# A first stage with one blanking transfer, an index worked out ahead of the sums, float32r sums and one-hots from two engines, and an attention stage with a third bank for turns

## The chip, the cores and the metric

The kernel runs on one core of a Trainium2 chip. The metric is the device time of one execution in microseconds (us), the median of the runs shown.

## The reference, cut to what matters

A graph has 1250 nodes with 512 features and 40000 edges (`src`, `dst`, and 96 + 32 + 4 attributes each). Four layers follow one another, each added to x and normalized:

```python
agg = jax.ops.segment_sum(edge_attr_96, edge_index[1], num_segments=1250)   # layer 0, before its MLP
...                                        # layer 1: messages over edges; layer 2: means over edges
for l in range(2):                         # layer 3: attention over the edges
    scores = jnp.einsum('ehd,ehd->eh', q[tgt], k[srcidx])
    m = jax.ops.segment_max(scores, tgt, num_segments=n)
    p = jnp.exp(scores - m[tgt])
    s = jax.ops.segment_sum(p, tgt, num_segments=n)
    agg = jax.ops.segment_sum((p / (s[tgt] + 1e-16))[:, :, None] * v[srcidx], tgt, num_segments=n)
```

## The kernel before, in words

The program is a row of stages (blocks); all engines meet at the end of each. Two are touched.

**The first stage (`sort_edges`)** sorts the edges by tile of 128 nodes and writes each as a record of 40 floats into `records` in HBM, and sums the 96 attributes by `dst`. The edges lie as 125 partitions x 320; a chunk is 16 columns (2000 edges), and there are 20 chunks, with four buffers (slots) for what is loaded and two for what is split.
- SP loads for each chunk the 96 attributes (`features`, L225), the 32 (L229, 128 bytes an edge) and the 4 (L230, 16 bytes an edge) into `stage`; from chunk 4 on it waits until the chunk that used the slot has been scattered.
- VectorE first works out where each edge goes: `tile_i` and its casts (L368 to L375), `member` and `rank` (L377, L380), then, from the totals that TensorE adds up over the partitions (L291, L292), the offsets and at last `slot_i` (L406) and `group_tile` (L411). Then comes `fill` for each chunk: `add_keys` (L340 to L344, completes the records in `stage` and gives them free for scattering) and `use_features` (L349 to L364).
- `use_features` and ScalarE's `split` cut the float32 attributes into three bfloat16 parts (L314, L356, L316, L358), and VectorE makes 16 one-hot rows a chunk, `other_hot`, 125 x 1280 bfloat16 (L364). TensorE multiplies them (L300): 16 columns x 3 parts x pieces of 512, 512 and 256, which is 144 matmuls a chunk. The features of chunks 0 and 1 are used in the middle of the index work.
- GpSimd scatters (L280): 16 indirect DMAs a chunk, 320 in all, each of 125 records. It starts once `blanked` says that all groups that will not be filled whole are written with blanks: SP does this after its first four chunks' loads, by one transfer for the last 9 groups (L236) and ten for the last group of each tile, at addresses that depend on the index (L243).

The stage ends when the last scatter has been issued and the engines meet; the next stage (`count_edges`, GpSimd's L479 first) reads the records.

**Attention (`attention`, called once a layer)** goes over 10 tiles x 4 pairs of heads. For a pair TensorE computes the scores against all 1280 nodes (`score`, L1885, 5 PSUM banks 0 to 4), VectorE adds the mask and takes the minimum (L1973), ScalarE takes the exponential of each head (L1936, `raised`), TensorE turns the 20 blocks of 128 x 128 (`turn`, L1900) into banks 5 and 6, four blocks at a time, ScalarE copies each bank out into `pt` (L1947, `turned_out`), TensorE multiplies by the values (`mix`, L1914, into `ps_o`, columns 0 to 127 of bank 7) and VectorE writes the result (L1979, `written`). TensorE's order is score of the next pair, turn, mix; ScalarE's is the copies of this pair, then the exponentials of the next. With two banks a turn waits for the copy of the turn two before it.

Of the kernel before, what the change touches and what calls it, by code (L numbers as in the profile page):

```python
# [34 lines left out]
FULL = -(-EDGES // GROUP)  # L35
# [3 lines left out]
CHUNK = 16  # L39
EA96, EA32, EA4 = 96, 32, 4  # L40
# [101 lines left out]
def sort_edges(k):  # L142
# [3 lines left out]
    with ExitStack() as ctx:  # L146
# [21 lines left out]
        last_group = sb("last_group", [EP, TILES], I32)  # L168
# [9 lines left out]
        parts = [sb(f"attr_parts{b}", [EP, 3, CHUNK, EA96], BF16) for b in range(2)]  # L178
        other_c = [sb(f"other_c{b}", [EP, CHUNK]) for b in range(2)]
        rest = sb("attr_rest", [EP, CHUNK, EA96])  # L180
        hot = [sb(f"other_hot{f}", [EP, COLS], BF16) for f in range(CHUNK)]
# [7 lines left out]
        blanked, last_known = k.sem("blanked"), k.sem("last_known")  # L189
# [6 lines left out]
        hot_ready, hot_used, sums_out = k.sem("hot_ready"), k.sem("hot_used"), k.sem("sums_out")  # L196
        ps_before, ps_every = k.psum[0:EP, 0, 0:TILES], k.psum[0:EP, 1, 0:TILES]
# [13 lines left out]
        with nc.Block() as block:  # L211
            @block.sync
            def _(sp):
# [6 lines left out]
                def fetch(n):  # L220
                    b, at = n.slot, bass.ds(n.g * CHUNK, CHUNK)
                    if n.reaches(SLOTS):

                        sp.wait_ge(split_dve, 2 * (n.g - SLOTS + 1))
# [7 lines left out]
                def write_blanks():  # L232

                    empty = blank[:].rearrange("p t c -> p (t c)")
                    sp.wait_ge(blank_ready, 1)
                    sp.dma_start(k.records[FULL * GROUP:, :].rearrange("(g p t) c -> p g (t c)", p=P, t=SUB),  # L236
                                 empty[:, None, :].broadcast_to([P, GROUPS - FULL, SUB * REC])).then_inc(blanked, 16)
                    sp.wait_ge(last_known, 1)
                    for b in range(TILES):
                        group = sp.value_load(last_group[0:1, b:b + 1], min_val=0, max_val=GROUPS - 1)  # L240

                        sp.wait_ge(blanked, 16 * (b + 1))
                        sp.dma_start(k.records[bass.ds(group * GROUP, GROUP), :].rearrange("(p t) c -> p (t c)", p=P),  # L243
                                     empty).then_inc(blanked, 16)

                def fetch_and_blank(n):
                    fetch(n)
                    if n.fixed and n.g == SLOTS - 1:
                        write_blanks()

                over_chunks(sp, fetch_and_blank)

            @block.gpsimd
            def _(pool):
# [32 lines left out]
            def _(pe):  # L287
# [6 lines left out]
                def add_up(n):  # L294
                    pe.wait_ge(split_dve, 2 * n.g + 2)
                    for f in range(CHUNK):
                        pe.wait_ge(hot_ready, n.g * CHUNK + f + 1)
                        for j in range(3):
                            for c0, cw in CHUNKS:
                                mm = nc.tensor.matmul(ps_sums[:, c0:c0 + cw], parts[n.two][:, j, f], hot[f][:, c0:c0 + cw],  # L300
                                                      start=n.fixed and n.g == 0 and f == 0 and j == 0,
                                                      stop=n.fixed and n.g == chunks - 1 and f == CHUNK - 1 and j == 2)
                        mm.then_inc(hot_used, 1)

                over_chunks(pe, add_up, sum_totals)

            @block.scalar
            def _(act):
                def split(n):
# [5 lines left out]
                    act.wait_ge(split_dve, 2 * n.g + 1)  # L315
                    nc.scalar.activation(parts[n.two][:, 1], rest[:], ACT.Copy).then_inc(split_act, 1)  # L316

                over_chunks(act, split)
# [4 lines left out]
            def _(dve):  # L323
# [22 lines left out]
                def use_features(n):  # L346
# [5 lines left out]
                    dve.wait_ge(split_act, 2 * n.g + 1)  # L352
                    if n.reaches(1):

                        dve.wait_ge(split_dve, 2 * n.g)
# [4 lines left out]
                    for f in range(CHUNK):  # L360
                        if n.reaches(1):

                            dve.wait_ge(hot_used, (n.g - 1) * CHUNK + f + 1)
                        v.tensor_scalar(hot[f][:], k.node[0:EP, :], other[:, f:f + 1], None,  # L364
# [7 lines left out]
                use_features(Turn(0, 0, SLOTS, chunks))  # L372
# [10 lines left out]
                use_features(Turn(0, 1, SLOTS, chunks))  # L383

# [9 lines left out]

                v.tensor_scalar(last_group[:], grp_end[:], -1.0, 0.0, ALU.add, ALU.max).then_inc(last_known, 1)
# [12 lines left out]
                st.done(v.tensor_scalar(group_tile[:], group_no[:], grp_start[:, 1:2], None, ALU.is_ge))  # L408
                st.settle()
                for b in range(2, TILES):  # L410
# [1771 lines left out]
```

## Time and profile before

| what | us |
|---|---|
| three runs, median (lowest to highest) | 4397.59 (4393.01 to 4402.19) |
| the profiled execution, its own time | 4401.06 |
| its span in the trace | 4398.9 |
| first stage, to GpSimd's next instruction | 0 to 629.7 |
| attention of layer 0, and of layer 1 | 3370 to 3699, and 3916 to 4246 |

The profile gives busy time by engine (PE is TensorE, PEld its weight loads, DVE VectorE, ACT ScalarE, POOL GpSimd, SP SyncE). Over the span PE is busy 85%, DVE 55%, ACT 41% and POOL 45%, but each of the two stages has its own order, so they are read by their timelines: start and length in us, engine and line, names, number, and in brackets how long the engine had been idle and what released it. "issue" is time in which nothing that the profile shows was waited for.

### The profile page before, as it was taken

To read this page: it belongs to the slowest core of one execution; us is meant where nothing else is said; L and a number is where in the kernel's file an instruction comes from. 1 tells how busy PE (TensorE), PEld (TensorE's weight loads), DVE (VectorE), ACT (ScalarE), POOL (GpSimd) and SP (SyncE) were. 2 spreads that over 40 slices of the span, in tenths; PEclk is the share of its full clock that TensorE was granted. 3 is DMA by queue.
4 is the path that set the end of the run, shared out by engine and by line. 5 is a ranking of instruction groups with operands and counts; after the bars stand their busy time and mean duration, and the time that the engine had idled before them with its cause. 6 is when DMAs were issued, how large, how long until landed. Compare 5 with 4: busy or idle time off the path is not lost. (4 is left out here: it accounts for less than half of the span.)

```text
span 4398.9 us, 65605 instructions
## 1 busy us (share of the span) xinstructions
PE 3744.3 (85%) x19500; PEld 2473.2 (56%) x19523; DVE 2399.2 (55%) x4277; ACT 1787.7 (41%) x3519; POOL 1967.7 (45%) x1967
## 2 busy tenths in 40 slices
PE   7999926659983899996999999994979998799984
PEld 4666612225532577774777777772445776357762
DVE  6444417861024599995888888874331344224345
ACT  1111017751001355554666666651112664126641
POOL 1888889970000466666999999950000000000001
PEclk9999969999996799998999999997999999899997
DMA  3222222010001466786555555533100100000000
GB/s 89 52 51 51 44 56 67 22 75 0 0 0 31 138 199 197 198 179 172 157 160 158 159 159 158 158 91 131 61 0 28 38 24 1 20 18 19 24 1 24
DMA packets 296551, 352.91 MB, mean 80 GB/s; under 512 B 127045, under 2 KB 234689, under 8 KB 296170
## 3 DMA queue, kind: packets, MB, share of 16 engines
q0 software_dynamic: 60928, 168.30, 14.7%
q1 hardware_dynamic: 217846, 164.89, 13.1%
q10 hardware_dynamic: 17652, 18.05, 1.2%
q8 instruction: 78, 1.28, 0.1%
q14 instruction: 47, 0.39, 0.0%
HBM read 299.49 MB, written 51.28 MB: 80 GB/s over the span
## 5 line engine op out<-in xcount | busy, mean ns | idle before, releaser
L300 PE MATMUL psum<-other_hot,attr_parts 125*96 125x512 bf16 (+1 forms) x2880 | 524.6, 345 | 44.6 <-DVE other_hot L364 44.6
L280 POOL DMA_INDIRECT records<-stage,index x320 | 441.5, 1380 | 179.8 <-issue 179.8
L1504 PEld LDWEIGHTS psum<-message,scaled 128*128 128x128 f32 x2112 | 402.4, 191 | 205.1 <-issue 169.0
L1504 PE MATMUL psum<-message,scaled 128*128 128x256 f32 x2112 | 514.1, 380 | 0.0
L1467 POOL TENSOR_SCALAR mhot<-lane,rec_m 128x128 bf16<-128x128 f16 x352 | 466.9, 1327 | 12.4
L300 PEld LDWEIGHTS psum<-other_hot,attr_parts 125*96 125x96 bf16 x2880 | 341.9, 124 | 226.4 <-DVE attr_parts L358 32.0
L1536 ACT ACTIVATE scaled<-mhot,rec_m 128x128 f32<-128x128 bf16 x1408 | 445.1, 390 | 2.1 <-POOL mhot L1467 2.1
L1457 POOL DMA_INDIRECT xsrc<-xs_d,rec_m x352 | 363.1, 1032 | 107.1 <-issue 63.1
L1168 POOL DMA_INDIRECT source<-p_d,rec_h x352 | 333.6, 948 | 168.1 <-issue 82.7
L539 PE MATMUL psum<-other_wide,key_hot 128*128 128x512 bf16 (+1 forms) x1034 | 207.4, 348 | 193.0 <-POOL key_hot L499 191.7
L1502 PE MATMUL psum<-message,scaled 128*128 128x512 f32 x704 | 360.2, 593 | 0.0
L1525 ACT ACTIVATE left<-psum 128x512 f32<-128x512 f32 x352 | 210.1, 597 | 325.3 <-PE psum L1489 325.3
L1973 DVE CUSTOM_DVE_ANT_0 s<-psum,near_by 128x1280 f32<-128x1280 f32 x160 | 232.2, 1489 | 187.9 <-PE psum L1885 177.6
L1569 DVE TENSOR_TENSOR message<-weights,xsrc 128x768 f32<-128x768 f32 x352 | 334.1, 949 | 0.0
L1862 POOL COPY q<-qt 128x512 f32 (+1 forms) x20 | 12.1, 609 | 671.9 <-POOLq L611 669.2
L1489 PE MATMUL psum<-mix,stack 128*128 128x512 f32 x704 | 286.8, 489 | 30.2 <-DMA stack<-stack_d 19.5
L1563 DVE TENSOR_TENSOR weights<-left,psum 128x512 f32<-128x512 f32 x352 | 241.5, 686 | 125.0 <-ACT left L1525 96.9
L1947 ACT ACTIVATE pt<-psum 128x512 f32<-128x512 f32 x400 | 221.5, 595 | 203.5 <-PE psum L1900 203.5
L1853 POOL COPY sums<-summed 128x8 f32 (+1 forms) x20 | 3.8, 190 | 626.9 <-ACT s L1936 626.9
L499 POOL TENSOR_SCALAR key_hot<-lane,record 128x128 bf16<-128x128 f16 x352 | 273.6, 791 | 0.0
L539 PEld LDWEIGHTS psum<-other_wide,key_hot 128*128 128x128 bf16 x1056 | 97.2, 99 | 303.2 <-issue 113.7
L1900 PE MATMUL psum<-ident,s 128*128 128x128 f32 x1600 | 231.9, 284 | 39.8 <-ACT pt L1947 37.7
(282 smaller groups left out, 6466.4 us busy)
## 6 DMA issues: line engine op xcount, KB each, us to landing
stack<-stack_d SPq DMA_DIRECT2D x352, 128.0 KB, 3.6
stack_d<-parts SPq DMA_DIRECT2D x176, 128.0 KB
features<-in_edge_attr SPq DMA_DIRECT2D x20, 750.0 KB
near_by<-by_target_d SPq DMA_DIRECT2D x20, 640.0 KB, 4.0
w<-in_L_gnn_W SPq DMA_DIRECT2D x4, 2048.0 KB
record<-records SPq DMA_DIRECT2D x88, 80.0 KB, 1.8
rec_h<-records SPq DMA_DIRECT2D x88, 80.0 KB
rec_m<-records SPq DMA_DIRECT2D x88, 80.0 KB, 2.7
```

The lines of the kernel that those rows point to most:

```text
L280: nc.gpsimd.indirect_dma_start(k.records[:, :], bass.IndirectOffsetOnAxis(ap=index[b][:, f:f + 1], axis=0), stage[b][:, f, :], None).then_ ...
L300: mm = nc.tensor.matmul(ps_sums[:, c0:c0 + cw], parts[n.two][:, j, f], hot[f][:, c0:c0 + cw], start=n.fixed and n.g == 0 and f == 0 and j ...
L499: last = nc.gpsimd.tensor_scalar(key_hot[n.two][:, t], k.lane[:], record[n.slot][:, t, C_KEY:C_KEY + 1], None, ALU.is_equal)
L539: last = nc.tensor.matmul(ps[n.two][:, c, 0:cw], key_hot[n.two][:, t], other_hot[t][:, c0:c0 + cw], start=t == 0, stop=t == SUB - 1)
L1168: nc.gpsimd.indirect_dma_start(source[n.slot][:, t, :], None, k.p1_d[:, :], bass.IndirectOffsetOnAxis(ap=record[n.slot][:, t, C_OTHER:C_OT ...
L1457: nc.gpsimd.indirect_dma_start(source[n.slot][:, t, :], None, k.xs_d[:, :], bass.IndirectOffsetOnAxis(ap=record[n.slot][:, t, C_OTHER:C_OT ...
L1467: nc.gpsimd.tensor_scalar(hot[n.two][:, t], k.lane[:], record[n.slot][:, t, C_KEY:C_KEY + 1], None, ALU.is_equal).then_inc(hot_ready, 1)
L1489: last = nc.tensor.matmul(ps[t % 2].rearrange("p q u -> p (q u)"), stack[n.slot][:, t // 2, kind, (t % 2) * P:(t % 2 + 1) * P].bitcast(F32 ...
L1502: nc.tensor.matmul(by_kind, scaled[t][:, 0], message[t][:, 0:4], start=t == 0, stop=False)
L1504: last = nc.tensor.matmul(by_kind[:, 0:2 + m:1 + m], scaled[t][:, 1 + m], message[t][:, 4 + m:8:3 - m], start=False, stop=t == SUB - 1 and ...
L1536: last = nc.scalar.activation(scaled[t][:, m], hot[n.two][:, t], ACT.Copy, scale=record[n.slot][:, t, SH + m:SH + m + 1])
L1569: v.tensor_tensor(mt[:, 1:7].rearrange("p (q m) u -> p q m u", q=2), wt[:, 2:4].unsqueeze(2).broadcast_to([P, 2, 3, P]), x1.unsqueeze(1).b ...
```

## The change

In the first stage (1) SP's eleven blanking transfers become one, on ScalarE's queue as its first instruction, over all 88 groups (7.2 MB in rows of 640 bytes); the scatters wait for it alone. (2) The index is worked out with nothing between; both early uses of features are gone, every chunk's follows its `add_keys`, and `group_tile` is worked out after chunk 0. (3) The attributes are split into two float32r parts (ScalarE's copy and what VectorE subtracts), so that there are 96 matmuls a chunk. (4) The one-hots are float32r, in 8 buffers where there were 16; VectorE makes 11 of 16, ScalarE 5, in two steps (the distance, then one minus it, cut at zero). In attention (5) the 20 blocks are turned in six goes of 4, 4, 3, 4, 4 and 1 blocks into banks 5, 6, 7, 5, 6 and 5; the three in bank 7 lie over `ps_o`, so they wait for `written` of the pair before, and the mix waits for their copy; the last block is turned between the mixes of columns 6 and 7.

```diff
+HOTS = 8
+ACT_HOTS = tuple(range(2, CHUNK, 3))
...
-        parts = [sb(f"attr_parts{b}", [EP, 3, CHUNK, EA96], BF16) for b in range(2)]
+        parts = [sb(f"attr_parts{b}", [EP, 2, CHUNK, EA96], F32R) for b in range(2)]
-        hot = [sb(f"other_hot{f}", [EP, COLS], BF16) for f in range(CHUNK)]
+        hot = [sb(f"other_hot{f}", [EP, COLS], F32R) for f in range(HOTS)]
+        apart = sb("apart", [EP, COLS], F16)
...
-                over_chunks(sp, fetch_and_blank)
+                over_chunks(sp, fetch)
...
-                    pool.wait_ge(blanked, 16 * (TILES + 1))
+                    pool.wait_ge(blanked, 16)
...
+                act.wait_ge(blank_ready, 1)
+                act.dma_start(k.records.rearrange("(g p t) c -> p g (t c)", p=P, t=SUB),
+                              blank[:].rearrange("p t c -> p (t c)")[:, None, :].broadcast_to([P, GROUPS, SUB * REC])
+                              ).then_inc(blanked, 16)
+                def hots(n):
+                    act.wait_ge(picked, n.g + 1)
+                    for i, f in enumerate(ACT_HOTS):
...
+                        nc.scalar.activation(apart[:], k.node[0:EP, :], ACT.Abs, bias=other_c[n.two][:, f:f + 1],
+                                             scale=-1.0).then_inc(apart_ready, 1)
...
+                            act.wait_ge(hot_used, n.g * CHUNK + f - HOTS + 1)
+                        nc.scalar.activation(hot[f % HOTS][:], apart[:], ACT.Relu, bias=k.ones[0:EP, 0:1], scale=-1.0
+                                             ).then_inc(act_hot_ready, 1)
...
-                    v.tensor_tensor(rest[:], wide[n.slot][:], part[:, 0], ALU.subtract).then_inc(split_dve, 1)
-                    dve.wait_ge(split_act, 2 * n.g + 2)
-                    v.tensor_tensor(part[:, 2], rest[:], part[:, 1], ALU.subtract).then_inc(split_dve, 1)
+                    v.tensor_tensor(part[:, 1], wide[n.slot][:], part[:, 0].bitcast(F32), ALU.subtract
+                                    ).then_inc(split_dve, 1)
...
+        turns = ((0, 4, 0, -1), (4, 4, 1, -2), (8, 3, 2, None), (11, 4, 0, 0), (15, 4, 1, 1), (19, 1, 0, 3))
-        ps_t = [k.psum[:, 5 + b] for b in range(2)]
+        ps_t = [k.psum[:, 5], k.psum[:, 6], k.psum[:, 7]]
...
+                        if before is None:
+                            pe.wait_ge(written, e)
+                        else:
+                            pe.wait_ge(turned_out, e * loads_a_pair + before + 1)
...
+                    pe.wait_ge(turned_out, e * loads_a_pair + max(l, 2) + 1)
...
-                        turn(*pair(0))
-                        mix(*pair(0))
+                        for l in range(loads_a_pair - 1):
+                            turn(*pair(0), l)
+                        for c in range(TILES):
+                            if c == TILES - 3:
+                                turn(*pair(0), loads_a_pair - 1)
+                            mix(*pair(0), c)
```

On VectorE, at the start of the first stage, before:

```order
L370 CAST other_f<-other_i 125x320
L349 COPY other_c<-other_f 125x16
L356 TENSOR_TENSOR attr_rest<-features,attr_parts 125x1536
L358 TENSOR_TENSOR attr_parts<-attr_rest,attr_parts 125x1536
L364 TENSOR_SCALAR other_hot<-node,other_c 125x1280 x16
L373 CAST tile_f<-tile_i 125x320
```

and in the changed kernel, from the same cast to the end of the first chunk (a few lines of index work left out in the middle):

```order
L377 CAST other_f<-other_i 125x320
L379 CAST tile_f<-tile_i 125x320 [waits sorting]
...
L408 TENSOR_SCALAR slot_i<-slot_f 125x320 [waits sorting]
L351 MEMSET stage 125x16x2 [waits record_features_in0,sorting]
L352 COPY index<-slot_i 125x16
L353 COPY stage<-other_i 125x16
L355 COPY stage<-local 125x16
L360 COPY other_c<-other_f 125x16
L364 TENSOR_TENSOR attr_parts<-features,attr_parts 125x1536 [waits split_act,features_in0]
L371 TENSOR_SCALAR other_hot<-node,other_c 125x1280 [waits picked]
```

The features of chunk 0 moved from ahead of the index to behind the scatter's data, and those of chunk 1 with them.

On TensorE, one pair of attention, between the last score (L1885) and the next, before:

```order
L1900 MATMUL psum<-ident,s_11 128x128 [waits turned_out,raised]
L1900 MATMUL psum<-ident,s_11 128x128 x3
L1900 MATMUL psum<-ident,s_11 128x128 [waits turned_out]
L1900 MATMUL psum<-ident,s_11 128x128 x3
L1900 MATMUL psum<-ident,s_11 128x128 [waits turned_out]
L1900 MATMUL psum<-ident,s_11 128x128 x3
...
L1914 MATMUL psum<-pt,vr 64x128 [waits turned_out,written]
L1914 MATMUL psum<-pt,vr 64x128 x3
```

and in the changed kernel:

```order
L1914 MATMUL psum<-ident,s_11 128x128 [waits turned_out]
L1914 MATMUL psum<-ident,s_11 128x128 x3
L1914 MATMUL psum<-ident,s_11 128x128 [waits written]
L1914 MATMUL psum<-ident,s_11 128x128 x2
L1914 MATMUL psum<-ident,s_11 128x128 [waits turned_out]
L1914 MATMUL psum<-ident,s_11 128x128 x3
...
L1925 MATMUL psum<-pt,vr 64x128
L1914 MATMUL psum<-ident,s_11 128x128 [waits turned_out]
L1925 MATMUL psum<-pt,vr 64x128 [waits turned_out]
```

The third go of turns waits for `written` where it waited for a copy, and a single block stands among the mixes.

## Rows read from the trace of the kernel before

**Rows 1.** Timeline, start of the first stage, VectorE, SP and the first scatter.

```profile
13.11 0.33 DVE L368 TENSOR_SCALAR tile_i<-key_i 125x320 int32<-125x320 int32 x1 [7.73 <-DMA other_i<-in_dst]
...
13.94 0.17 DVE L349 COPY other_c<-other_f 125x16 f32<-125x16 f32 x1
...
32.97 0.33 DVE L373 CAST tile_f<-tile_i 125x320 f32<-125x320 int32 x1
...
43.51 0.17 DVE L382 COPY total<-rank 125x10 f32<-125x10 f32 x1
...
56.05 0.16 DVE L386 TENSOR_SCALAR cnt_i<-psum 125x10 int32<-125x10 f32 x1
...
67.76 0.33 DVE L406 TENSOR_SCALAR slot_i<-slot_f 125x320 int32<-125x320 f32 x1
...
68.91 16.37 SPq L243 DMA_DIRECT2D records<-blank  x10
...
87.75 1.42 POOL L280 DMA_INDIRECT records<-stage,index  x1 [82.63 <-issue]
```

**Rows 2.** GpSimd's line of scatters: durations in ns, least, median and most.

```profile
L280 POOL DMA_INDIRECT records<-stage,index x320: 1182/1187/2722, 87.7 to 625.3; - x160
```

**Rows 3.** Timeline, first GpSimd instruction of the next stage.

```profile
629.68 10.76 POOL L479 MEMSET counts<- 128x12800 f32 x1 [3.23 <-POOLq L211]
```

**Rows 4.** Timeline of one chunk in the middle of the first stage.

```profile
262.41 1.76 DVE L356 TENSOR_TENSOR attr_rest<-features,attr_parts 125x1536 f32<-125x1536 f32 x1
262.62 2.61 POOL L280 DMA_INDIRECT records<-stage,index  x1 [0.30 <-issue]
...
267.39 8.17 DVE L364 TENSOR_SCALAR other_hot<-node,other_c 125x1280 bf16<-125x1280 f16 x16
...
269.06 1.71 POOL L280 DMA_INDIRECT records<-stage,index  x1 [0.30 <-issue]
```

**Rows 5.** Timeline, TensorE's matmuls of the last chunk.

```profile
543.35 26.13 PE L300 MATMUL psum<-other_hot,attr_parts 125*96 125x512 bf16 x144 [1.26 <-DVE other_hot L364]
```

**Rows 6.** Timeline of TensorE elsewhere: float32r matmuls (L1489), then float32 (L1502).

```profile
2499.91 0.81 PE L1489 MATMUL psum<-mix,stack 128*128 128x512 f32 x2
2500.57 1.02 PE L1502 MATMUL psum<-message,scaled 128*128 128x512 f32 x2
2501.42 0.38 PE L1504 MATMUL psum<-message,scaled 128*128 128x256 f32 x1
```

**Rows 7.** Timeline, a cast of 320 elements into float32 on VectorE.

```profile
13.35 0.32 DVE L369 CAST key_f<-key_i 125x320 f32<-125x320 int32 x1
```

**Rows 8.** DMA issues of the first stage: the larger blanking transfer, us to landing last.

```profile
records<-blank SPq DMA_DIRECT2D x1, 720.0 KB, 7.0
```

**Rows 9.** Window while it moves: clock, DMA share and GB/s are last.

```profile
65.00:68.00 3.00, 3.00 (x18) 1.95 (x17) 2.96 (x2) 0.00 (x0) 0.00 (x0) 1.00 0.86 245
```

**Rows 10.** Timeline of one pair in attention, without weight loads.

```profile
3961.73 1.09 PE L1900 MATMUL psum<-ident,s 128*128 128x128 f32 x8
...
3962.48 1.08 ACT L1947 ACTIVATE pt<-psum 128x512 f32<-128x512 f32 x2 [2.05 <-PE psum L1900]
...
3963.13 1.14 PE L1900 MATMUL psum<-ident,s 128*128 128x128 f32 x8 [0.31 <-ACT pt L1947]
...
3964.47 0.66 PE L1900 MATMUL psum<-ident,s 128*128 128x128 f32 x4 [0.20 <-ACT pt L1947]
...
3965.06 2.40 PE L1914 MATMUL psum<-pt,vr 128*64 128x128 f32 x40
3965.17 0.60 ACT L1947 ACTIVATE pt<-psum 128x512 f32<-128x512 f32 x1 [0.26 <-PE psum L1900]
3965.66 1.35 ACT L1936 ACTIVATE s<-s,low 128x1280 f32<-128x1280 f32 x1
...
3967.40 2.42 PE L1885 MATMUL psum<-kt,q 64*128 64x512 f32 x12
...
3968.26 0.19 ACT L1936 ACTIVATION_READ_ACCUMULATOR s<-s,low 128x1 f32 x1
...
3969.74 0.33 PE L1900 MATMUL psum<-ident,s 128*128 128x128 f32 x1
```

More of the change, by code:

```diff
@@ L34 @@
 GROUPS += -GROUPS % SLOTS
-FULL = -(-EDGES // GROUP)
 EP = 125
@@ L39 @@
 CHUNK = 16
+HOTS = 8
+ACT_HOTS = tuple(range(2, CHUNK, 3))
+DVE_HOTS = tuple(f for f in range(CHUNK) if f not in ACT_HOTS)
 EA96, EA32, EA4 = 96, 32, 4
@@ L294, in add_up @@
                 def add_up(n):
[L295 removed]
+                    pe.wait_ge(split_dve, n.g + 1)
                     for f in range(CHUNK):
[L297 to L298 removed]
+                        if f in ACT_HOTS:
+                            pe.wait_ge(act_hot_ready, n.g * len(ACT_HOTS) + ACT_HOTS.index(f) + 1)
+                        else:
+                            pe.wait_ge(hot_ready, n.g * len(DVE_HOTS) + DVE_HOTS.index(f) + 1)
+                        for j in range(2):
                             for c0, cw in CHUNKS:
[L300 removed]
+                                mm = nc.tensor.matmul(ps_sums[:, c0:c0 + cw], parts[n.two][:, j, f], hot[f % HOTS][:, c0:c0 + cw],
                                                       start=n.fixed and n.g == 0 and f == 0 and j == 0,
[L302 removed]
+                                                      stop=n.fixed and n.g == chunks - 1 and f == CHUNK - 1 and j == 1)
                         mm.then_inc(hot_used, 1)
[L305 removed]
+                sum_totals()
+                over_chunks(pe, add_up)
             @block.scalar
@@ L1904, in mix @@
-                def mix(n, j):
-                    e = (tiles0 + n.g) * pairs_a_tile + j
-                    if n.reaches(1) or j >= 1:
-                        pe.wait_ge(written, e)
-                    for c in range(TILES):
-                        if c % 2 == 0:
-                            pe.wait_ge(turned_out, e * loads_a_pair + c // 2 + 1)
-                        for hh in range(2):
-                            h0 = (2 * j + hh) * DH
-                            last = nc.tensor.matmul(ps_o[hh * DH:hh * DH + DH], vr[:, c, h0:h0 + DH], pt[:, c, hh],
-                                                    start=c == 0, stop=c == TILES - 1)
-                    last.then_inc(mixed, 1)
+                    b0, blocks, bank, before = turns[l]
@@ new lines, in turn @@
+                    if l == 0:
+                        pe.wait_ge(raised, 2 * e + 2)
+                    if n.reaches(1) or j >= 1:
+                        if before is None:
+                            pe.wait_ge(written, e)
+                        else:
+                            pe.wait_ge(turned_out, e * loads_a_pair + before + 1)
+                    elif before is not None and before >= 0:
+                        pe.wait_ge(turned_out, e * loads_a_pair + before + 1)
+                    for i in range(blocks):
+                        c0 = (b0 + i) // 2 * P
+                        last = nc.tensor.transpose(ps_t[bank][:, i * P:(i + 1) * P],
+                                                   s[j % 2][(b0 + i) % 2][:, c0:c0 + P], k.ident[:])
@@ new lines, in turn, with mix @@
+                    last.then_inc(turned, 1)
+                def mix(n, j, c):
+                    e = (tiles0 + n.g) * pairs_a_tile + j
+                    l = next(l for l, turn in enumerate(turns) if turn[0] + turn[1] > 2 * c + 1)
+                    pe.wait_ge(turned_out, e * loads_a_pair + max(l, 2) + 1)
+                    for hh in range(2):
+                        h0 = (2 * j + hh) * DH
+                        last = nc.tensor.matmul(ps_o[hh * DH:hh * DH + DH], vr[:, c, h0:h0 + DH], pt[:, c, hh],
+                                                start=c == 0, stop=c == TILES - 1)
+                    if c == TILES - 1:
+                        last.then_inc(mixed, 1)
@@ L1941, in turn @@
                     e = (tiles0 + n.g) * pairs_a_tile + j
-                    for l in range(loads_a_pair):
+                    for l, (b0, blocks, bank, _) in enumerate(turns):
                         if l == 0 and (n.reaches(1) or j >= 1):
```

86 lines of the change are left out of this document (32 added, 54 removed).

## The prediction, made before the changed kernel was run

> **What bounds the kernel now.** The chain of waits covers only the last few microseconds, so I read each of the two stages where it stands: first the timeline of its start, then the line that is busy without a gap, then one repetition.
>
> In the first stage GpSimd's scatters set the end. The first starts at 87.75 us [rows 1]; the line's last starts at 625.3 and takes 1.19, so it ends at about 626.5, and the next stage follows at 629.68 after 3.23 us idle [rows 2, 3]. Between scatters stand 0.30 us of issue [rows 4], so an undisturbed one costs 1.187 + 0.30 = 1.49 us and 320 cost 477. They took 538.7, so 61 are lost to something. [Rows 4] show to what: a scatter that starts 0.2 us after a subtraction on VectorE takes 2.61 (1.42 more), and during the one-hots one takes 1.71 (0.52 more). The last three chunks have no VectorE work beside them, so the 61 us belong to about 17 chunks, 3.6 each: 1.4 for the subtraction and 2.2 for the one-hots. TensorE's last chunk begins at 543.35 and takes 26.13 [rows 5]: it is nearly as slow as the scatters (27.5 a chunk) but is done 57 us before them. Its work is not on the path.
>
> In attention TensorE is the bound. In [rows 10] it turns from 3961.73, mixes from 3965.06, scores from 3967.40 and turns again at 3969.74: 8.01 us a pair, 80 pairs. A float32 matmul of 512 columns follows the next after 0.427 us (0.85 for two, [rows 6]), so a block of 128 columns costs 0.107 and 20 of them 2.15 of the 3.33 us of turning. The rest, about 1.1, are two stops for ScalarE's copies (shown as 0.31 and 0.20, since a matmul's listed length hides the start of the stop) and the restarts behind them. ScalarE's own loop (first copy 0.75 us after the turn begins, exponentials 3965.66 to 3968.45) ends 1.3 us before the next turn.
>
> **The first stage: when the scatters start.** They need the index, chunk 0's records and the blanks.
> - Index: `slot_i` ends at 68.09. Chunk 0's features go (13.94 to 32.97, 19.0 us), and chunk 1's (43.68 to 56.05, less about 1.0 for the totals' way over TensorE, which stays: 11.4). 68.1 - 19.0 - 11.4 = 37.7 [rows 1]. With the blanks moving from about 4 us on, the edge ends that come at 13.11 come later. The large transfer shares with x until about 10 us; no row shows how, and I put 4 us, between 0 and 10: 41.7.
> - Blanks: 88 groups are 7.2 MB. At the 245 GB/s of a window in which 9 groups move [rows 9] they take 29, so 33 us if alone. Taken instead by the 720 KB that landed 7.0 us after issue [rows 8], 7040 KB take 68: 72. They are not alone: x and chunk 0's loads share the transfer engines, and chunk 0's records in turn wait for their 4000 small pieces between the blanks' rows. I take 54.5 for the first scatter, nearer the low end, since most of the 7.0 us is latency and a queue's rest. Bounds: 44 (the index) and 78. ScalarE's queue stands still while the large transfer is issued; its first split is then late, but VectorE needs it only once the index is done. So the start gains 87.75 - 54.5 = 33 us (10 to 44).
>
> **How fast they then go.** Per chunk one subtraction goes and one stays. The second subtraction's scatters were not seen to be long, so I leave 1.4. The one-hots are now 4-byte. No row has this form; below it costs the 0.51 of now (8.17/16, [rows 4]). A 320-element cast into float32 takes 0.32 and 16 elements take 0.17 [rows 1, 7]: 0.49 ns an element, so 1280 take 0.63 + 0.16 = 0.79 us. At the subtraction's 1.76 per 1536 [rows 4] they would take 1.47, the upper bound. I take 0.79, a row of one tensor input like this. Eleven take 8.7 us where sixteen took 8.2: the same blocking, 2.2 to 2.3, a little less because half of them wait for TensorE to free one of 8 buffers and come one by one. I take 2.1, so 3.5 a chunk. But chunks 0 to 2, formerly ahead of the scatters, now run beside them: 20 x 3.5 = 70, and 477 + 70 = 547. Bounds: 2.4 a chunk (48) and, with one-hots at 1.47, 1.4 + 2.2 x 16.2/8.2 = 5.7 (114).
> The last scatter ends at 54.5 + 547 = 601.5 in place of 626.5: **25 us gained**.
>
> **What hides under the scatters.** TensorE: 16 x 2 x 1280 = 40960 columns a chunk. At 26.13 us for 61440 [rows 5] that is 17.4; at the float32r pair of [rows 6] (two of 512 columns from 2499.91 to 2500.57, 0.33 each with the start of the first in it) it is 26.4. I take 17.4 to 20, since that start does not recur. ScalarE: 10 steps at the 1.35 of a 1280-element row [rows 10] and one split of 1.5: 15. VectorE: 1.8 + 8.7 + about 1.5 of copies: 12. They take turns on 8 buffers, so a chunk may take 20, under the 27.4 of the scatters. These edits cost nothing while that holds; for each us that a chunk goes over 27.4, 20 are lost. `group_tile`, moved behind chunk 0 (3.3 us), delays the staging of chunk 1 to about 78, where GpSimd wants it at 81: the least cover of all, and 1 us late costs 1 us once. SP loses its eleven issues, so chunk 4's loads are only asked for earlier; GpSimd's queue keeps its order.
>
> **Attention.** From the first turn at 0: the three free goes of 4, 4 and 3 blocks end at 1.25 without a stop. The copies start at 0.75, 1.25 and 1.75 (0.50 apart, [rows 10]: two in 1.08) and end at 1.35, 1.84 and 2.24. Go 4 needs the first (1.40), go 5 the second (1.89): 0.15 and 0.05 of waiting where 1.1 were. Go 5 ends at 2.35; mixes start at 2.45 and run 0.214 each (2.34 for ten with the change to scores). After seven (4.0) comes the single block with a change of kind before and behind it, 0.35 in all; its copy runs from 4.48 to 4.76, column 9 waits for it to 4.81 and ends at 5.2. With 2.34 for the scores the pair takes 7.5. ScalarE's loop: the exponentials start behind the last copy at 4.66, take 2.79 and end at 7.45, and the turn can follow at 7.52. So both loops meet at about 7.53, where 8.01 were: 0.47 x 80 = **37.6 us gained**, between 20 (0.25: another stop for the last copy) and 52 (0.65: ScalarE's loop not felt).
>
> **Sum.** 25 + 38 = 63 us off the profiled execution's 4401.1 is 4338. That execution is 3.5 us above the median of the three runs, so the forecast for a median is **4335 us**. Nothing between the stages changes.
>
> **Rivals.**
> 1. *Longer one-hots hold the scatters up* (0.12). A scatter that met a one-hot waited 0.52, the length of one [rows 4]. If each of six a chunk waits for a whole one of 0.79, that is 4.8 + 1.4 = 6.2 a chunk, 124 in all: the last scatter ends at 656, 29 late, and the kernel takes 4397.6 + 29 - 38 = 4389. For: the wait then equals a one-hot. Against: 1.49 us between scatters may miss where 0.79 falls, and only half come in a row. The Trainium skill's "SBUF — State Buffer", SBUF: two separate sides, has VectorE and GpSimd share one port pair under an exclusive lock held for the whole instruction; the 2.61 us scatter, 0.2 us behind the start of a 1.76 us subtraction, agrees. Its "VectorE: DVE Perf Modes", perf-mode tier table, gives a 4-byte tensor_scalar two elements a cycle where a 2-byte one has four; by it a chunk's one-hots hold the lock 1.38 times as long (an estimate from that page: 11 x 1280/2 against 16 x 1280/4 cycles), which makes 3.0 of the 2.2, 4.4 a chunk, 88 in all and 4353 for the kernel.
> 2. *The blanks are slow* (0.10): the first scatter at 78, a gain of 10 less 9: 4359.
> 3. *Float32r is as slow as float32* (0.05, the other side): L1502 takes 0.427 for 512 columns [rows 6], so a chunk takes 34.2; TensorE bounds the stage, 57 + 684 = 741 in place of 626.5: +115 - 38 = 4475. It decides from 27.4 us a chunk. Against: the float32r pair just ahead of it is faster.
> 4. *Attention gains nothing* (0.07): the copies and exponentials form a loop of 8: 4373.
> The forecast has 0.66.
>
> **Range and chances.** The likeliest case alone spans 4310 to 4360. To hold 8 in 10 the range takes in rivals 2 and 4: 4306 to 4376; above it lie rivals 1 and 3. A change under 0.2% (8.8 us) can't be told from none. Rival 1 at 4389 is at that edge; slower 0.06, the same 0.04, faster 0.90.
>
> **What would show it.** The first scatter near 54, the last near 602; scatters beside one-hots of 0.8 us at most 1.9 us; one-hots of VectorE 0.8, of ScalarE 2 x 1.36; float32r matmuls about 0.18 apart on average; 7.5 us between results of attention. A first scatter past 70, 6 us lost a chunk, TensorE chunks over 27 or a pair of 8 would each prove its step wrong.

## The result, and the profile after

The changed kernel takes **4327.37 us** (median of 4 runs, 4320.04 to 4328.09), where the kernel before took 4399.89 (4 runs, 4393.01 to 4403.44). The ratio is 0.9833, with a 95% interval of 0.9816 to 0.985. The forecast was 4335, 8 us above the measured time. The profiled span went from 4398.9 to 4325.1 us, 73.8 less, and three places make it up:

| place | before, us | after, us | gained | forecast |
|---|---|---|---|---|
| first scatter starts | 87.75 | 46.79 | 41.0 | 33 |
| first scatter to the last one's end | 538.7 | 544.8 | -6.1 | -8 |
| first stage in all (start of the next one) | 629.68 | 594.79 | 34.9 | 25 |
| attention, 80 pairs, write to write | 7.948 | 7.565 | 31 | 37.6 |
| unchanged stages between and behind | | | 8 | 0 |

The last line is the rest, 73.8 - 34.9 - 31. In the fourteen traces of this study, which all share these stages, the way from the first stage's end to attention's first scores lies between 2730.7 and 2743.3 us. It took 2741.4 us before and 2736.3 after, so 5 of the 8 us lie there, and they are within what the traces differ by.

The start of the first stage, in the timeline of the changed kernel (start, duration, engine, line, operation, and what ended the idle time), answers to [rows 1]:

```profile
3.25 0.44 ACTq L305 DMA_DIRECT2D records<-blank  x1
...
9.15 23.16 SPq L232 DMA_DIRECT2D stage<-in_edge_attr  x1
15.75 0.33 DVE L375 TENSOR_SCALAR tile_i<-key_i 125x320 int32<-125x320 int32 x1 [10.35 <-DMA other_i<-in_dst]
...
40.00 0.33 DVE L408 TENSOR_SCALAR slot_i<-slot_f 125x320 int32<-125x320 f32 x1
...
45.35 0.09 DVE L351 MEMSET stage<- 125x32 f32 x1 [5.02 <-DMA stage<-in_edge_attr]
...
46.79 1.91 POOL L263 DMA_INDIRECT records<-stage,index  x1 [41.65 <-issue]
```

The page's list of DMA issues has the large transfer (the last figure is us from issue to landing), where [rows 8] had the one of 720 KB:

```profile
records<-blank ACTq DMA_DIRECT2D x1, 7040.0 KB, 40.8
```

Three things come together between 40 and 47 us. The index is there at 40.3. The blanks land at 3.25 + 40.8 = 44.05. Chunk 0's records come 1.3 us behind them: VectorE waits for that DMA until 45.35 (L351). So the last of the three is the small pieces of `stage`. SP takes 23.16 us over issuing them while the blanks move, where it took 14.09 in the kernel before.

GpSimd's scatters as one line (least, median and most in ns, first and last start), and their end and the next stage in GpSimd's timeline, answer to [rows 2, 3]:

```profile
L263 POOL DMA_INDIRECT records<-stage,index x320: 1182/1191/2783, 46.8 to 590.4; - x160
```

```profile
590.45 1.19 POOL L263 DMA_INDIRECT records<-stage,index  x1 [0.30 <-issue]
594.79 10.76 POOL L483 MEMSET counts<- 128x12800 f32 x1 [3.15 <-POOLq L213]
```

A chunk in the middle answers to [rows 4]:

```profile
306.37 1.19 POOL L263 DMA_INDIRECT records<-stage,index  x1 [0.31 <-issue]
...
312.22 1.76 DVE L364 TENSOR_TENSOR attr_parts<-features,attr_parts 125x1536 fp32r<-125x1536 f32 x1
...
312.34 2.78 POOL L263 DMA_INDIRECT records<-stage,index  x1 [0.30 <-issue]
...
313.89 6.33 DVE L371 TENSOR_SCALAR other_hot<-node,other_c 125x1280 fp32r<-125x1280 f16 x7
...
315.43 1.45 POOL L263 DMA_INDIRECT records<-stage,index  x1 [0.30 <-issue]
```

A scatter alone takes 1.19 us. Beside VectorE's run of seven one-hots (6.33 / 7 = 0.90 each) it takes 1.45. The stage's lines on the page (busy us, mean ns, idle time before them and what ended it) say what TensorE and the two makers of one-hots do:

```profile
L263 POOL DMA_INDIRECT records<-stage,index x320 | 447.6, 1399 | 138.9 <-issue 138.9
L286 PE MATMUL psum<-other_hot,attr_parts 125*96 125x512 f32 (+1 forms) x1920 | 401.6, 373 | 96.7 <-DVE other_hot L371 96.7
...
L371 DVE TENSOR_SCALAR other_hot<-node,other_c 125x1280 fp32r<-125x1280 f16 x220 | 198.7, 936 | 86.5 <-PE psum L286 84.5
```

The matmuls are busy 401.6 us in 20 chunks, 20.1 a chunk, and the last of them starts at 526.4, 65 us before the scatters end. The float32r sums are hidden, as forecast.

One pair of attention answers to [rows 10], in TensorE's and ScalarE's rows of the timeline:

```profile
3932.02 2.48 PE L1914 MATMUL psum<-ident,s 128*128 128x128 f32 x19
...
3932.70 2.45 ACT L1963 ACTIVATE pt<-psum 128x512 f32<-128x512 f32 x5 [0.82 <-PE psum L1914]
...
3934.43 1.75 PE L1925 MATMUL psum<-pt,vr 128*64 128x128 f32 x28
...
3936.11 0.33 PE L1914 MATMUL psum<-ident,s 128*128 128x128 f32 x1
3936.37 0.88 PE L1925 MATMUL psum<-pt,vr 128*64 128x128 f32 x12
...
3937.18 2.42 PE L1893 MATMUL psum<-kt,q 64*128 64x512 f32 x12
...
3939.57 1.67 PE L1914 MATMUL psum<-ident,s 128*128 128x128 f32 x12
```

The nineteen blocks turn in 2.41 us with no stop inside (8, 8 and 4 blocks with two stops took 3.33 in [rows 10]), and the single block stands inside the mixes. From turn to turn this pair takes 7.55 us.

### The profile page after: what moved, and what is told of

The parts are those of the page before. It is cut to its first block and busy times, and to the rows that moved or that the text cites. A ratio compares the mean times of both kernels' runs of the same rounds, so it can differ in the third digit from the quotient of the medians.

```text
span 4325.1 us, 63919 instructions
## 1 busy us (share of the span) xinstructions
PE 3623.6 (84%) x18562; PEld 2428.6 (56%) x18563; DVE 2398.9 (55%) x4156; ACT 2025.0 (47%) x3779; POOL 1977.5 (46%) x1967
## 5 line engine op out<-in xcount | busy, mean ns | idle before, releaser
L263 POOL DMA_INDIRECT records<-stage,index x320 | 447.6, 1399 | 138.9 <-issue 138.9
L286 PE MATMUL psum<-other_hot,attr_parts 125*96 125x512 f32 (+1 forms) x1920 | 401.6, 373 | 96.7 <-DVE other_hot L371 96.7
L286 PEld LDWEIGHTS psum<-other_hot,attr_parts 125*96 125x96 f32 x1920 | 299.7, 172 | 198.3 <-DVE other_hot L371 53.9
L1963 ACT ACTIVATE pt<-psum 128x512 f32<-128x512 f32 (+1 forms) x480 | 218.2, 531 | 178.0 <-PE psum L1914 177.9
L371 DVE TENSOR_SCALAR other_hot<-node,other_c 125x1280 fp32r<-125x1280 f16 x220 | 198.7, 936 | 86.5 <-PE psum L286 84.5
## 6 DMA issues: line engine op xcount, KB each, us to landing
records<-blank ACTq DMA_DIRECT2D x1, 7040.0 KB, 40.8
```

The source lines that it names most:

```text
L263: nc.gpsimd.indirect_dma_start(k.records[:, :], bass.IndirectOffsetOnAxis(ap=index[b][:, f:f + 1], axis=0), stage[b][:, f, :], None).then_ ...
```

## The experiments

Each run changes one thing, in the kernel before or in the changed one. Times are medians. The ratios are to runs of the kernel before on the same chip (4400.4 to 4401.4 us).

**The two halves apart.** The first run is the kernel before with the changed attention, which the diff shows; the second is the changed kernel with this diff reversed.

```diff
-        pairs_a_tile, loads_a_pair = HEADS // 2, 2 * TILES // 4
+        turns = ((0, 4, 0, -1), (4, 4, 1, -2), (8, 3, 2, None), (11, 4, 0, 0), (15, 4, 1, 1), (19, 1, 0, 3))
+        loads_a_pair = len(turns)
...
```

> The kernel before with the changed attention alone. Theory (the two stages add up, attention gives 15 us a layer because a pair takes 7.56 us in place of 7.95): about 31 us faster than before, 4369. Rival (the first stage's timing carries over into attention, or attention gives the 37.6 us of the prediction): 38 us or more, 4362 or less.

> The changed first stage with the attention of before. Theory: 35 to 41 us faster than before, 4359 to 4365, first scatter at 46.7 and last ending near 591. The rival is that some of the gain came from later stages that the shorter first stage moved: then 41 or more here and the later stages again shorter by 5 us.

Measured: 4366.19 us (ratio 0.9922, 0.9905 to 0.9938) with the attention alone, 4361.81 (0.9914, 0.9898 to 0.9931) with the first stage alone. They gain 34.2 and 38.6 us, 72.8 together, where both at once gain 72.5. Each gain is known to about 7 us, so the halves add up as far as these runs can tell. The 34.2 us of attention alone lie between its two expectations (31 and 38). Its pairs decide for the first: 7.59 us on average, 0.36 x 80 = 29 us less than before. With the first stage alone the first scatter starts at 46.75 and the last ends at 588.9, close to what was expected.

**The blanks alone, then the blanks and the index.** Both start from the kernel before and keep its three bf16 parts, 144 matmuls a chunk, and its sixteen one-hots on VectorE. The first takes only the one large transfer; the second also works the index out before any features are used.

```diff
-                over_chunks(sp, fetch_and_blank)
+                over_chunks(sp, fetch)
...
+                act.wait_ge(blank_ready, 1)
+                act.dma_start(k.records.rearrange("(g p t) c -> p g (t c)", p=P, t=SUB), ...)
...
 # second run only
-                use_features(Turn(0, 0, SLOTS, chunks))
...
-                use_features(Turn(0, 1, SLOTS, chunks))
...
+                over_chunks(dve, fill, place_groups)
```

> The kernel before, with its eleven blanking transfers replaced by the one on ScalarE's queue, and nothing else. Theory (the index, at 68.1 before and some 3 to 10 us later beside the large transfer, then sets the start): first scatter at 72 to 80, the scatters as slow as before, 8 to 15 us faster. Rival (the blanks were all that held the scatters): first scatter under 55, over 30 us faster.

> The kernel before with the one blanking transfer and the index ahead of all features, but still three bfloat16 parts, 144 matmuls and 16 one-hots a chunk, all on VectorE. Theory (float32r and ScalarE's share only keep TensorE and VectorE under the scatters, which could go on without): the first scatter at 47 as in the changed kernel; TensorE needs 26.1 a chunk, under the 27.4 of the scatters, but it starts late and works at its limit, so the stage ends by 600, 30 us or more faster than before. Rival (with the sums as before TensorE falls behind and sets the end: 48 + 20 x 26.1 + waits = 575 to 600 for its last chunk and VectorE is late with the records): one-hots wait for TensorE, scatters for records, gain under 20 us.

Measured: 4395.93 us (0.9988, 0.9979 to 0.9998) and 4364.45 (0.9919, 0.9902 to 0.9935). The timeline of the run with the blanks alone:

```profile
66.41 0.16 DVE L371 TENSOR_SCALAR cnt_i<-psum 125x10 int32<-125x10 f32 x1
...
78.14 0.33 DVE L391 TENSOR_SCALAR slot_i<-slot_f 125x320 int32<-125x320 f32 x1
...
83.13 2.40 POOL L261 DMA_INDIRECT records<-stage,index  x1 [77.99 <-issue]
```

Both expectations for the blanks alone were too high (8 to 15 us, and over 30). The blanks were waited for in the kernel before, but without them the index is the next to be waited for. It also comes later: `cnt_i` stands at 66.41 where it stood at 56.05 [rows 1], because chunks 0 and 1 still go first and their features now come behind the blanks. So the scatter starts 4.7 us after the index's end where it was 19.7, but the index is 10 us later. Of the 4.6 us that the first scatter gains, the scatters lose most again: they take 542.5 us from first to last, where they took 538.7, and the next stage starts at 628.81, 0.9 us earlier than before. The rest of the 4.5 us between the medians doesn't come from this stage, by its trace. With the index ahead as well, the first scatter starts at 46.8, and the first stage has nearly all its gain: the next stage starts at 597.2, 2.4 us behind the full change. The first of its two expectations held.

That run also shows a scatter beside lone 0.55 us one-hots, since TensorE with 144 matmuls is as slow as the scatters and hands the buffers back one at a time:

```profile
301.00 0.55 DVE L350 TENSOR_SCALAR other_hot<-node,other_c 125x1280 bf16<-125x1280 f16 x1 [1.07 <-PE psum L281]
301.30 1.32 POOL L261 DMA_INDIRECT records<-stage,index  x1 [0.30 <-issue]
```

GpSimd and VectorE run in step, one scatter and one one-hot every 1.62 us, and each one-hot costs its scatter 0.13 us.

**How many one-hots ScalarE makes.** The changed kernel gives it columns 2, 5, 8, 11 and 14 of 16. These runs give it none (its call that makes them is left out), seven, and every second one.

```diff
-ACT_HOTS = tuple(range(2, CHUNK, 3))
+ACT_HOTS = ()                            # none
+ACT_HOTS = (1, 3, 6, 8, 10, 13, 15)      # seven
+ACT_HOTS = tuple(range(1, CHUNK, 2))[:8] # eight
```

> The changed kernel with all 16 float32r one-hots of a chunk on VectorE, none on ScalarE. Theory (each of VectorE's one-hots costs GpSimd about 0.18 us, as 2.0 us for eleven in a steady chunk of 27.3 us): chunks of 28.2, the last scatter about 18 us later than in the changed kernel, 4345. Rival (one-hots cost nothing once they come one by one after TensorE): within 5 us of the changed kernel's 4327. Second rival (the prediction's first: each scatter waits for a whole one): 30 us or more slower than the changed kernel.

> The changed kernel with 7 of 16 one-hots on ScalarE (columns 1, 3, 6, 8, 10, 13, 15) and 9 on VectorE. Theory: ScalarE needs 7 x 2.9 + 1.5 = 22 us a chunk, under 27, and GpSimd loses 2 x 0.18 less a chunk: 5 to 7 us faster than the changed kernel, 4321. Rival (ScalarE's slower chunks let VectorE's one-hots and copies drift over more scatters): no gain.

> The changed kernel with every second one-hot on ScalarE, 8 of 16. Theory: ScalarE needs 8 x 2.9 + 1.5 = 24.7 us a chunk, still under the scatters' 27 in the middle, but over them in the first chunks, where the records of the next chunk wait for it: between 4320 and 4330. Rival (ScalarE becomes the bound, with its waits over 27 a chunk): the stage ends 5 to 20 us later than in the changed kernel.

Measured: none 4331.28 us (0.9842, 0.9826 to 0.9857), seven 4318.06 (0.981, 0.9796 to 0.9823), eight 4306.56 (0.9784, 0.9769 to 0.9799). Going from none to five is worth 4 us, where 18 were expected, from five to seven 9, where 5 to 7 were, and from five to eight 21, where at most 7 were. That is no fixed price for a one-hot: something else than their number differed.

**The same numbers, placed side by side.** To tell number from order, ScalarE gets eight, five and six columns at the end of a chunk, VectorE the ones before them; a fourth run gives it ten.

```diff
-ACT_HOTS = tuple(range(2, CHUNK, 3))
+ACT_HOTS = tuple(range(8, CHUNK))        # eight in a block
+ACT_HOTS = tuple(range(11, CHUNK))       # five in a block
+ACT_HOTS = tuple(range(10, CHUNK))       # six in a block
+ACT_HOTS = tuple(f for f in range(CHUNK) if f % 3 != 2)[:10]  # ten
```

> Columns 8 to 15 of a chunk come from ScalarE, columns 0 to 7 from VectorE: as many on each engine as in the run with every second column (4306.6 us), but side by side. If only the number of one-hots on VectorE counts, the time is that run's, 4302 to 4312 us, and a scatter is 1.33 us on average. If it counts that VectorE's one-hots do not follow on one another's heels, the eight in a row cost what the runs of the changed kernel cost, and the time goes back by 10 to 20 us, to 4317 to 4330, with chunks of scatters over 27 us.

> Columns 11 to 15 come from ScalarE, the eleven before them from VectorE in a row. If only the number counts, the time is the changed kernel's, 4322 to 4332 us. If what counts is that one-hots follow on one another's heels, it is that of the run with all on VectorE or above, 4330 to 4345 us.

> Two of each three columns (10 of 16) come from ScalarE. If fewer one-hots on VectorE go on paying, scatters fall towards 24.5 us a chunk and the time towards 4295 us. If ScalarE is now the limit, its chunk is 10 x 2.73 + 1.47 = 28.8 us, 20 of them are 576 us behind a first one at about 46, the last scatter ends near 625 us and the time is about 4360 us.

> Columns 10 to 15 come from ScalarE and the ten before them from VectorE in a row. In the run with five of them in a block a scatter beside two VectorE one-hots without a gap took 1.46 us against 1.19 alone, so a one-hot costs the scatters 0.14 us there; one fewer in each chunk is worth 20 x 0.14 = 2.8 us: about 4304 us, 4298 to 4311. A rival is that ScalarE's loop (6 x 2.73 + 1.47 = 17.9 us and the waits of a chunk), which held up the sums in the run with eight in a block, is too slow here too: then the sums end behind the last scatter, and the time is 4315 us or more.

Measured (six in a block was tried after the other three were known): eight in a block 4332.97 us (0.9846, 0.9829 to 0.9862), five in a block **4307.19** (0.9785, 0.9769 to 0.9802), six in a block 4307.38 (0.9785, 0.9772 to 0.9798), ten 4369.88 (0.9932, 0.9915 to 0.9948).

Five in a block is the opposite of what I expected. VectorE's one-hots follow on one another's heels, as many as in the changed kernel, and the time falls by 20 us. The lines of scatters, first of that run, then with eight in a block, in the window from 0 to 660 us (busy us, mean ns, idle):

```profile
L263 POOL DMA_INDIRECT records<-stage,index x320 | 426.6, 1333 | 139.0 <-issue 138.7 <-DVE stage L355 0.3
```

```profile
L263 POOL DMA_INDIRECT records<-stage,index x320 | 419.5, 1311 | 151.2 <-issue 136.9 <-DVE stage L355 14.4
```

(With six in a block the mean is 1324.) The mean of 1333 ns against 1399 in the changed kernel is 320 x 0.066 = 21 us, all of the gain. Added up scatter by scatter, what is lost beside one-hots falls from 46.7 to 28.7 us (18 us), and what is lost beside the subtractions from 21.1 to 18.0 (3 us). The timeline of the run with five in a block, from one chunk's features to the next's one-hots:

```profile
299.36 8.89 DVE L371 TENSOR_SCALAR other_hot<-node,other_c 125x1280 fp32r<-125x1280 f16 x10
300.10 1.45 POOL L263 DMA_INDIRECT records<-stage,index  x1 [0.31 <-issue]
301.86 1.46 POOL L263 DMA_INDIRECT records<-stage,index  x1 [0.30 <-issue]
...
318.46 1.76 DVE L364 TENSOR_TENSOR attr_parts<-features,attr_parts 125x1536 fp32r<-125x1536 f32 x1 [9.84 <-ACT attr_parts L301]
...
319.36 2.00 POOL L263 DMA_INDIRECT records<-stage,index  x1 [0.30 <-issue]
320.14 9.69 DVE L371 TENSOR_SCALAR other_hot<-node,other_c 125x1280 fp32r<-125x1280 f16 x11
```

With a scatter every 1.76 us, exactly two one-hots of 0.89 go by for each, and it takes 0.27 longer: 0.135 us for one. Now the changed kernel, where after the first seven or eight TensorE frees buffers one by one (chunk 1, timeline):

```profile
72.74 0.89 DVE L371 TENSOR_SCALAR other_hot<-node,other_c 125x1280 fp32r<-125x1280 f16 x1 [0.28 <-PE psum L286]
73.11 1.58 POOL L263 DMA_INDIRECT records<-stage,index  x1 [0.30 <-issue]
74.99 1.30 POOL L263 DMA_INDIRECT records<-stage,index  x1 [0.30 <-issue]
75.06 0.89 DVE L371 TENSOR_SCALAR other_hot<-node,other_c 125x1280 fp32r<-125x1280 f16 x1 [1.44 <-PE psum L286]
76.22 0.89 DVE L371 TENSOR_SCALAR other_hot<-node,other_c 125x1280 fp32r<-125x1280 f16 x1 [0.27 <-PE psum L286]
76.60 1.57 POOL L263 DMA_INDIRECT records<-stage,index  x1 [0.30 <-issue]
78.47 1.31 POOL L263 DMA_INDIRECT records<-stage,index  x1 [0.30 <-issue]
78.55 0.89 DVE L371 TENSOR_SCALAR other_hot<-node,other_c 125x1280 fp32r<-125x1280 f16 x1 [1.44 <-PE psum L286]
```

These four scatters lose 0.39, 0.11, 0.38 and 0.12 us to four one-hots: 0.25 each, nearly twice as much. Each one-hot follows its forerunner by a gap of 0.3 or 1.4 us.

What decides is not that a one-hot stands alone, but how much of VectorE's instruction is left when the scatter starts. The scatters at 73.11 and 76.60 start with 0.52 and 0.51 us of a one-hot to run, and lose 0.39 and 0.38. The scatter at 301.30 above starts with 0.25 left and loses 0.13; the one at 312.34 starts with 1.64 of the subtraction left and loses 1.59. In the fourteen traces 504 scatters have one VectorE instruction running at their start and no other beside them. 496 of them lose what is left of it less 0.13 us, within 0.03. The 2147 scatters with nothing beside them take 1.18 to 1.20 us. The run with every second column has one-hots by themselves at both ends of the scale:

```profile
315.11 0.89 DVE L371 TENSOR_SCALAR other_hot<-node,other_c 125x1280 fp32r<-125x1280 f16 x1 [1.86 <-PE psum L286]
315.39 1.67 POOL L263 DMA_INDIRECT records<-stage,index  x1 [0.31 <-issue]
...
318.97 1.18 POOL L263 DMA_INDIRECT records<-stage,index  x1 [0.30 <-issue]
319.76 1.02 DVE L371 TENSOR_SCALAR other_hot<-node,other_c 125x1280 fp32r<-125x1280 f16 x1 [1.44 <-PE psum L286]
320.45 1.38 POOL L263 DMA_INDIRECT records<-stage,index  x1 [0.30 <-issue]
```

The first scatter starts with 0.61 us of the one-hot left and loses 0.48. The second is 0.79 us old when its one-hot begins, and loses nothing; the one behind it starts with 0.33 left and loses 0.19.

So **the order of the one-hots sets how far VectorE is through one when a scatter starts, and that sets what the scatter loses**. In a row, two one-hots take as long as a scatter with its issue, and each scatter starts at the same place, with 0.3 us left. One by one, behind TensorE, every second scatter starts with 0.5 left. That the order costs 20 us is shown by the run; how a scatter's loss follows from what is left is read from the traces, and no run moved it by itself. A block of five for ScalarE lets VectorE's eleven go in one row, since by then TensorE has freed the buffers; columns 2, 5, 8 spread among them tie VectorE to TensorE's and ScalarE's steps. In the run with ScalarE in every second column there are lone ones too (0.16 us lost for each), but VectorE makes only eight a chunk.

With six in a block each chunk has one fewer, and the last scatter ends at 567.9 us where it ended at 570.7: 2.8 earlier, the 20 x 0.14 that were expected, though 1.3 of it is lost less beside the subtractions. The medians, 4307.4 and 4307.2, don't separate the two.

Eight in a block fits neither of its expectations. Its scatters are the cheapest of the three, 1311 ns where 1330 were expected if the number alone counts, but they wait 14.4 us for their records (L355), the last one ends at 575.9, and the next stage starts only at 599.9: ScalarE's chunk of 8 x 2.73 + 1.47 = 23.3 us and its waits for TensorE (the line L322 waited 69.5 us for TensorE's sums in 500 us) make the sums end at 598.0, and the next stage waits for them. With ten, the same from the start, in the timeline of GpSimd, ScalarE and TensorE:

```profile
632.37 3.73 PE L286 MATMUL psum<-other_hot,attr_parts 125*96 125x512 f32 x18 [0.41 <-ACT other_hot L322]
636.13 1.23 ACT L331 ACTIVATE sums_t<-psum 96x1280 f32<-96x1280 f32 x1 [3.82 <-PE psum L286]
637.64 10.76 POOL L483 MEMSET counts<- 128x12800 f32 x1 [17.84 <-POOLq L213]
```

TensorE waits for ScalarE's one-hots, and ScalarE's chunks bound the stage, as the second of the two expectations had it (28.8 us a chunk and 4360 us were expected, 29.1 to 29.8 in most chunks and 4370 us measured).

**Attention: which loop holds the pair.** The single block is turned one column of mixes earlier, so that its copy, and ScalarE's exponentials behind it, are done earlier.

```diff
-                            if c == TILES - 3:
+                            if c == TILES - 4:
```

> The changed kernel with the last block of attention turned before the mix of column 6 in place of column 7. Theory (ScalarE's loop of copies and exponentials, which ends 0.14 us before the next turn, sets the pair of 7.56): the last copy comes 0.2 us earlier, TensorE's loop of about 7.5 takes over, 7.51 a pair, 3 to 4 us faster in all. Rival (TensorE's loop sets it already): 7.56 as before, no change.

Measured: 4329.3 us (0.9835, 0.9821 to 0.9848), and 7.565 us a pair on average: no change from the changed kernel in either. A pair of the middle of the layer, in its timeline:

```profile
3937.84 1.35 ACT L1952 ACTIVATE s<-s,low 128x1280 f32<-128x1280 f32 x1
...
3939.59 1.68 PE L1914 MATMUL psum<-ident,s 128*128 128x128 f32 x12
```

The second exponential, with the 0.19 us that reads its sum, now ends at 3939.28, 0.31 us before the next turn. In the changed kernel it ended at 3939.43, 0.14 before it. The average hides what this gave: in the middle of a layer a pair takes 7.51 us where it took 7.55, as the theory had it, and 7.533 for 7.566 over all gaps but a layer's last. The last pair of each layer took it back, 8.69 us for 7.54. These are its turns on TensorE, then the window over them (the clock is the third last figure), and then the same turns in the changed kernel:

```profile
4165.15 3.91 PE L1914 MATMUL psum<-ident,s 128*128 128x128 f32 x19 [2.03 <-ACT s L1952]
```

```profile
4165.70:4169.00 3.30, 3.30 (x18) 2.97 (x16) 0.00 (x0) 2.28 (x4) 0.00 (x0) 0.50 0.00 0
```

```profile
4166.43 2.55 PE L1914 MATMUL psum<-ident,s 128*128 128x128 f32 x19 [2.24 <-ACT s L1952]
```

TensorE had stood idle for 2.0 us and then turned at a granted clock of 0.50, the lower of its two levels (1.2 GHz). In the changed kernel it stood idle for 2.2 us and the clock stayed at 1.00. So in the middle of a layer ScalarE's loop held the changed kernel's pairs, by 0.04 us; right behind it stands TensorE's own work of 7.51. Two slow last pairs (2.3 us) cancel what the other 76 gained (2.5). Why the clock fell here is not tested; the run with attention alone has such a last pair too, of 9.01 us, in one of its two layers.

**The best version** is the changed kernel with one line of numbers altered. Every second column, a block of five or a block of six to ScalarE: 4306.56, 4307.19 and 4307.38 us, 20 us under the changed kernel. These runs don't separate the three.

## Why the prediction was right, and where its steps were not

- **First scatter, forecast 54.5, measured 46.8: the term that was mis-sized.** The index came at 40.3 where 41.7 was forecast, and `tile_i` was 2.6 us later where 4 was put. The blanks were put too slow: 7040 KB landed 40.8 us after their issue, 7.21 MB / 40.8 us = 177 GB/s, between the 245 GB/s of [rows 9] (33 us) and the share worked out from [rows 8] (72). The step that a full transfer and chunk 0's pieces would add up was wrong: they ran together and ended 1.3 us apart. Chunk 0's records, which came last, had no term of their own; so 54.5 was a guess between 44 and 78 and not a sum.
- **"ScalarE's queue stands still while the large transfer is issued" was wrong.** The issue took 0.44 us. The queue that stood still was SP's, 23.16 us over chunk 0's records in place of 14.09.
- **The scatters' length, forecast 547, measured 544.8: the sum right, its split wrong.** A one-hot took 0.89 to 0.94 us and not 0.79. The middle chunks lost about 27.3 - 23.9 = 3.4 us to VectorE (2.2 beside one-hots, 1.2 beside the subtraction), close to the 3.5 of the forecast. But the first five lost 4.3 to 6.4 and the last three nothing, where the forecast had 3.5 on each of 20. That the two cancelled is luck. "A little less because half of them ... come one by one" had the sign wrong: in the changed kernel those that came one by one cost 0.25 and those in a row 0.135.
- **Rival 1** (each of six waits for a whole one-hot, 6.2 a chunk) fell in its price, and was near in its mechanism: a scatter waits for what is left of the instruction that runs when it starts, which is seldom a whole one. The reading it rests on, that the scatter of 1.71 in [rows 4] waited for one one-hot of 0.52, is not what happened: scatters follow there every 2.02 us, four one-hots go by in that time, and each costs 0.13. The rival's second price (4.4 us a chunk, 4353 us) fell too: eleven one-hots took 9.9 us where sixteen took 8.2, 1.2 times as long and not 1.38, and a middle chunk lost 3.4. The Trainium skill's page "SBUF — State Buffer", section SBUF: two separate sides, has VectorE and GpSimd lock each other out for an instruction's whole length. For the scatter the trace agrees: it is held until VectorE's running instruction is nearly over (1.64 us left, 1.59 lost; 0.52 left, 0.39 lost). The other way round it doesn't: the one-hot that begins at 75.06, 0.07 us behind a scatter's start, takes its usual 0.89 us.
- **Rivals 2, 3 and 4** fell: the blanks landed at 44, a float32r chunk took 20.1 us of matmul and not 34.2, and attention gained 31 us.
- **Hidden work: right.** TensorE's forecast of 17.4 to 20 a chunk was met at its upper end (20.1). With the old sums (144 bf16 matmuls) kept, the next stage starts only 2.4 us later: float32r and shared one-hots, half of the first stage's diff, are worth little here, and in the order that was chosen ScalarE's share saves 4 us.
- **Attention, 7.53 forecast, 7.565 measured, but 37.6 us forecast and 31 gained.** The new pair was worked out nearly rightly. The base was not: 8.01 was read from one pair, from turn to turn, and the average over a layer's 39 gaps was 7.948, with a last one of 6.77. Of the 7 us that are missing the base makes 5 and the new pair 3. The term 0.47 x 80 should have been 0.38 x 80 = 31. That ScalarE's and TensorE's loops meet was right within 0.04 us in the middle of a layer (7.55 and 7.51).

In all the forecast had 25 + 38 = 63 us. What came was 35 + 31 = 66, and 8 more from stages that were not changed. The two terms missed by 10 and by 7 us with opposite signs, so it is luck that their sum fits better than either of them.

## What to carry to other kernels

Where an engine's small instructions run beside another's that sets the pace, look at their order before their number: with as many one-hots on VectorE, putting them in one row was worth 20 us. When a wait goes, price the one behind it: the blanks alone were worth 4.5 us at most, and 36 with the index moved ahead too. Take the base of a repeated step from an average over many of them, and look at the single ones as well: an unchanged average of 7.565 us hid pairs that were faster and a last one that was slower.

## What the hardware showed that I had not expected

- What a VectorE one-hot costs a GpSimd scatter doesn't follow its length: 0.13 us at 0.51 long in a row, 0.13 at 0.55 by itself, 0.135 at 0.89 in a row, 0.25 at 0.89 one by one in the changed kernel. It follows what is left of it when the scatter starts, less 0.13 us, in 496 of 504 scatters that met one instruction alone. Where the 0.13 us come from, no run tells.
- A single transfer of 7040 KB takes its queue 0.44 us to issue. The small pieces of `stage`, issued beside it, take theirs 23.16 us, and those of the chunks from the sixth on 3.4 to 3.8.
